# Sums and parts of y assigned to pairs of units by a planner, folds in place, and the last tile's y completed by DVE

## The diff under test

A planner, `plan()`, computes for each sum the pair in which it is due (6 pairs after its group's first pair for a quad group, 3 for an inner one), moves it to the next free pair, and then places the parts of y, each two pairs after the one before it or after its bank's last sum, or later where a pair is taken. `products` and `folds` are replaced by two rings: even units of a group go to `firsts` (seven groups deep), odd ones to `seconds` (three deep), and POOL adds `seconds` to `firsts` in place. In the last tile the first three parts of output half 1 are made in pairs 57, 59 and 61; both halves are copied out with the bias by ACT without the last bank, the parts of the last bank are made by themselves after the end, and DVE adds them to the copies. The quad loads of `x_quads` and the matrices are arranged in another order with the same sizes. The lists `DMA_GROUPS`, `HALVED` and `POOL_UNITS` are empty, so the branches for them do nothing.

```diff
-PRODUCT_RING = 3
-FOLD_RING = 4
+FIRST_RING = 7
+SECOND_RING = 3
+DMA_RING = 4
...
-VISITS = {g + (2 if kind == "in" else 4 if g + 1 in IN_GROUP else 3): g for g, (kind, a, u) in enumerate(GROUPS)}
-VISITS = dict(sorted(VISITS.items()))
-
-Y_AT = {27: (0, 0), 28: (0, 1), 29: (0, 2), 34: (0, 3), 35: (1, 0), 36: (1, 1), 37: (1, 2), 38: (1, 3)}
-SUM_ORDER = list(VISITS.values())
+DMA_GROUPS = ()
+HALVED = ()
+POOL_UNITS = ()
+
+LAG = {"pool": 6, "in": 3, "dma": 8, "halved": 8}
 LAST_UNFOLDED = (29, 30)
-
-
-def folded(t, g):
-    return GROUPS[g][0] == "quad" and not (t == TILES - 1 and g in LAST_UNFOLDED)
-
-
-FOLD_ORDER = [(t, g) for t in range(TILES) for g in range(G) if folded(t, g)]
-FOLD_AT = {tg: f for f, tg in enumerate(FOLD_ORDER)}
+HALF_OF = {g: h for pair in HALVED for h, g in enumerate(pair)}
+
+
+def plan():
+
+    due = []
+    for g, (kind, _, _) in enumerate(GROUPS):
+        if kind == "in":
+            due += [(2 * g + LAG["in"], ("sum", g, 0)), (2 * g + LAG["in"], ("sum", g, 1))]
+        elif g in HALF_OF:
+            if HALF_OF[g]:
+                due.append((2 * g + LAG["halved"], ("halved", *next(pair for pair in HALVED if g in pair))))
+        else:
+            due.append((2 * g + LAG["dma" if g in DMA_GROUPS else "pool"], ("sum", g, 0)))
+    slots, taken, last, groups, ends = {}, set(), 0, [], []
+
+    def put(at, item):
+        while at % (2 * G) in taken:
+            at += 1
+        taken.add(at % (2 * G))
+        slots[at] = item
+        return at
+
+    for at, item in sorted(due):
+        if item[0] == "halved" or item[2] == 0:
+            if groups and len(groups) % BANK_GROUPS == 0:
+                ends.append(last)
+                last += 1
+            groups += item[1:] if item[0] == "halved" else item[1:2]
+        last = put(max(at, last + 1), item)
+    ends.append(last)
+    at = 0
+    for o, k in [(0, 0), (0, 1), (0, 2), (0, 3), (1, 0), (1, 1), (1, 2), (1, 3)]:
+        at = put(max(at + 2, ends[k] + 2), ("y", o, k))
+    return dict(sorted(slots.items())), groups, ends
+
+
+SLOTS, SUM_ORDER, BANK_ENDS = plan()
+Y_ENDS = [max(at for at, item in SLOTS.items() if item[:2] == ("y", o)) for o in range(2)]
+
+LAST_Y = {57: 0, 59: 1, 61: 2}
+
+
+def tail(t, g):
+
+    return t == TILES - 1 and all(at >= 2 * G for at, item in SLOTS.items() if item[0] != "y" and g in item[1:3 if item[0] == "halved" else 2])
+
+
+def how_folded(t, g):
+    if GROUPS[g][0] == "in" or t == TILES - 1 and g in LAST_UNFOLDED:
+        return None
+    return "dma" if g in DMA_GROUPS and not tail(t, g) else "pool"
+
+
...
+POOL_FOLDS = [(t, g) for t in range(TILES) for g in range(G) if how_folded(t, g) == "pool"]
...
+        last_y = (y_ps[:, :], terms[(N * TILES - 3) % TERM_RING][:, 0, :])
+        last_y_sb = (y_sb[:, :], seconds[:, (G * TILES - 3) % SECOND_RING, 0, :COLS])
...
+        def home(t, g, i):
+
+            at = G * t + g
+            return (firsts[:, at % FIRST_RING], seconds[:, at % SECOND_RING])[i % 2][:, i // 2, :]
+
+        def wait_home(eng, t, g, i):
+
+            before = G * t + g - (FIRST_RING, SECOND_RING)[i % 2]
+            if before >= 0:
+                if i % 2 and how_folded(*divmod(before, G)):
+                    wait_second_added(eng, *divmod(before, G))
+                else:
+                    eng.wait_ge(groups_summed, summed(*divmod(before, G)))
+
...
+            sp.wait_ge(last_y_added, 1)
+            sp.dma_start(out[0, TILES - 1], last_y_sb[0]).then_inc(y_stored, 16)
...
             def sum_rows(t, g, c, rows, at, first):
 
                 s = SUM_ORDER.index(g)
                 r = 4 * (s % BANK_GROUPS)
-                slot = (G * t + g) % PRODUCT_RING
                 for q in range(4):
-                    kind = 0
-                    if folded(t, g):
-                        source = folds[rows, FOLD_AT[t, g] % FOLD_RING, q // 2, COLS * (q % 2):COLS * (q % 2) + COLS]
-                    elif GROUPS[g][0] == "quad":
-                        source = products[rows, slot, q // 2 * 2 + c, q % 2, :]
+                    if GROUPS[g][0] == "quad":
+                        kind, source = 0, home(t, g, q // 2 * 2 + c)[rows, COLS * (q % 2):COLS * (q % 2) + COLS]
                     else:
-                        source = products[rows, slot, q, c, :]
-                        kind = 1 + c
+                        kind, source = 1 + c, home(t, g, q)[rows, COLS * c:COLS * c + COLS]
...
-                elif k == BANKS - 1:
+                elif k == BANKS - (2 if t == TILES - 1 else 1):
                     mm.then_inc(y_ready, 1)
...
-            def y_part(o, k, to):
+            def last_part(o):
 
                 for q in range(4):
-                    mm = pe.matmul(to[32 * q:32 * q + 32], wt_sb[:, k, 128 * o + 32 * q:128 * o + 32 * q + 32],
-                                   pair_sums[:, k, :], start=k == 0, stop=False, tile_position=(0, 32 * q),
+                    mm = pe.matmul(last_y[o][32 * q:32 * q + 32], wt_sb[:, BANKS - 1, 128 * o + 32 * q:128 * o + 32 * q + 32],
+                                   pair_sums[:, BANKS - 1, :], start=True, stop=False, tile_position=(0, 32 * q),
                                    skip_group_check=True)
-                return mm
+                mm.then_inc(last_y_ready, 1)
 
             rounds = parts = 0
             for t in range(TILES):
                 for g in range(G):
                     wait_inputs(t, g)
-                    if (t, g) == (0, min(VISITS)):
-                        pe.wait_ge(consts_landed, 32)
-                    which = (t, VISITS[g]) if g in VISITS else (t - 1, VISITS.get(g + G))
-                    part = (t, *Y_AT[g]) if g in Y_AT else (t - 1, *Y_AT.get(g + G, ()))
-                    if which[0] < 0 or which[1] is None:
-                        two_units(t, g, 0, None, 0)
-                    else:
-                        two_units(t, g, 0, partial(half_sums, *which, 0), rounds % 2)
-                    if which[0] >= 0 and which[1] is not None and not folded(*which):
-                        two_units(t, g, 2, partial(half_sums, *which, 1), rounds % 2)
-                    elif part[0] >= 0 and len(part) == 3:
-                        two_units(t, g, 2, partial(half_y, *part), parts % 2)
-                    else:
-                        two_units(t, g, 2, None, 0)
+                    for i in (0, 2):
+                        at = 2 * g + i // 2
+                        of, item = (t, SLOTS[at]) if at in SLOTS else (t - 1, SLOTS.get(at + 2 * G))
+                        if t == TILES - 1 and at in LAST_Y:
+                            of, item = t, ("y", 1, LAST_Y[at])
+                        if (t, at) == (0, min(SLOTS)):
+                            pe.wait_ge(consts_landed, 32)
+                        if of < 0 or item is None:
+                            two_units(t, g, i, None, 0)
+                        elif item[0] == "sum":
+                            two_units(t, g, i, partial(half_sums, of, *item[1:]), rounds % 2)
+                        elif item[0] == "halved":
+                            two_units(t, g, i, partial(halved_sums, of, item[1:]), rounds % 2)
+                        else:
+                            two_units(t, g, i, partial(half_y, of, *item[1:]), parts % 2)
 
             last = TILES - 1
-            last_y = (y_ps[:, :], terms[(N * TILES - 3) % TERM_RING][:, 0, :])
-            sum_group(last, 28)
-            pe.wait_ge(products_ready, N * TILES - 2)
-            for k in range(BANKS - 1):
-                y_part(1, k, last_y[1])
-            sum_group(last, 29)
-            sum_group(last, 30)
+            for g in SUM_ORDER:
+                if tail(last, g):
+                    sum_group(last, g)
             pe.wait_ge(sums_saved, BANKS * TILES)
-            for o in range(2):
-                y_part(o, BANKS - 1, last_y[o]).then_inc(y_ready, 1)
+            pe.wait_ge(y_saved, 2 * TILES)
+            last_part(0)
+            last_part(1)
 
         @block.vector
         def _(dve):
             for t in range(TILES):
-                for g, (kind, a, u) in enumerate(GROUPS):
-                    if kind == "quad" and a == u + 1:
-                        dve.wait_ge(quad_landed[u], 16 * (t + 1))
-                    if kind == "in":
-                        dve.wait_ge(in_landed, 16 * (3 * t + a + 1))
-                    before = G * t + g - PRODUCT_RING
-                    if before >= 0:
-                        if folded(*divmod(before, G)):
-                            dve.wait_ge(folds_ready, FOLD_AT[divmod(before, G)] + 1)
-                        else:
-                            dve.wait_ge(groups_summed, summed(*divmod(before, G)))
+                for g in range(G):
+                    wait_factor(dve, t, g)
                     for i in range(GROUP):
-                        n = N * t + GROUP * g + i
-                        dve.wait_ge(terms_ready, n + 1)
```

(214 more changed lines are left out.)

29 lines of the change are left out of this document (18 added, 11 removed).

## The program it belongs to

```
rows, cols = np.triu_indices(num_fields, k=1)
p = feat_emb[:, rows, :]
q = feat_emb[:, cols, :]
pij = jnp.einsum('bpe,dpe,bpd->bp', p, kernel, q)
return pij @ W.T + b
```

## Where the time went without the edit

| | |
|---|---|
| median of 3 runs (lowest to highest) | 608.92 us (608.87 to 609.31) |
| the profiled execution | 609.27 us |
| its span | 607.4 us |
| PE busy | 597.1 us (98%) |
| DVE busy | 568.6 us (94%) |
| POOL busy | 503.1 us (83%) |
| ACT busy | 16.2 us (3%) |
| granted clock of PE, of full speed | 1.00 |
| chain that ended last | PE 98%, DMA 1%, ACT 1% |

### Profiler output for the unedited kernel

The page is one execution under the profiler, slowest core; times in us unless marked ns, Lnnn a source line. Parts: engine busy times, 40 slices in busy tenths (PEclk is TensorE's granted clock), DMA queues, the critical chain, the costliest instruction groups (busy, mean ns, idle before and its releaser), DMA issues.

```text
span 607.4 us, 22199 instructions
## 1 busy us (share of the span) xinstructions
PE 597.1 (98%) x10576; PEld 287.4 (47%) x10576; DVE 568.6 (94%) x496; ACT 16.2 (3%) x25; POOL 503.1 (83%) x114
## 2 busy tenths in 40 slices
PE   6999999999999999999999999999999999999997
PEld 1344444455455454445545545444445545444551
DVE  4999999999999999999999999999999899999982
ACT  0001000000000000000000000000000000000001
POOL 1979699889995979979999569996999677999680
PEclk9999999999999999999999999999999999999999
DMA  8994600163206150044310633006340245000000
GB/s 336 419 417 171 244 2 2 53 262 107 71 20 218 38 217 2 3 168 173 103 49 19 228 114 132 2 2 244 112 134 21 63 166 175 2 2 3 3 2 36
DMA packets 13482, 68.89 MB, mean 113 GB/s; under 512 B 1616, under 2 KB 1744, under 8 KB 11344
## 3 DMA queue, kind: packets, MB, share of 16 engines
q1 hardware_dynamic: 10368, 56.63, 25.8%
q10 hardware_dynamic: 3024, 10.84, 4.5%
HBM read 65.37 MB, written 2.10 MB: 111 GB/s over the span
## 4 chain that ended last, share of the span: by engine, by line
PE 98%; DMA 1%; ACT 1%; issue 0%; ACTq 0%
PE terms L247 78%; PE sums L277 16%; PE y_ps L315 4%; DMA k_sb<-in_k 1%; PE terms L344 0%; ACT L419 0%; ACT pair_sums L419 0%; PE y_ps L344 0%; ACT y_sb L423 0%; ACT products L423 0%; ACTq L425 0%; ACTq L422 0%; ACTq L418 0%
## 5 line engine op out<-in xcount | busy, mean ns | idle before, releaser
L247 PE MATMUL terms<-x_sb,k_sb 64*32 64x512 f32 x7936 | 588.0, 594 | 5.6 <-DMA k_sb<-in_k 5.4
L408 POOL TENSOR_TENSOR folds<-products 128x2048 f32<-128x2048 f32 x110 | 502.9, 4596 | 87.6 <-DVE products L398 86.8
L398 DVE TENSOR_TENSOR products<-terms,quad_x 128x1024 f32<-128x1024 f32 x448 | 514.5, 1215 | 26.2 <-PE terms L247 25.3
L247 PEld LDWEIGHTS terms<-x_sb,k_sb 64*32 64x32 f32 x7936 | 211.8, 106 | 234.0 <-issue 82.2
L277 PE MATMUL sums<-folds,sel_sb 64*32 64x512 f32 x1752 | 227.4, 589 | 0.5 <-ACT pair_sums L419 0.5
L277 PEld LDWEIGHTS sums<-folds,sel_sb 64*32 64x32 f32 x1752 | 55.9, 107 | 55.4 <-issue 29.8
L398 DVE TENSOR_TENSOR products<-terms,inner_x 128x1024 f32<-128x1024 f32 x48 | 55.5, 1217 | 1.6 <-PE terms L247 1.6
L315 PE MATMUL y_ps<-pair_sums,wt_sb 64*32 64x512 f32 x432 | 56.1, 589 | 0.0
L277 PE MATMUL sums<-products,sel_sb 64*32 64x512 f32 (+1 forms) x416 | 51.3, 589 | 0.0
L419 ACT COPY pair_sums<-sums 128x512 f32<-128x512 f32 x16 | 9.4, 586 | 451.9 <-PE sums L277 451.9
L277 PEld LDWEIGHTS sums<-products,sel_sb 64*32 64x32 f32 (+1 forms) x416 | 13.5, 107 | 12.4 <-issue 5.1
(11 more groups left out here) (1 smaller groups left out, 0.1 us busy)
## 6 DMA issues: line engine op xcount, KB each, us to landing
inner_x<-in_x_in SPq DMA_DIRECT2D x12, 2048.0 KB, 9.0
x_sb<-in_x SPq DMA_DIRECT2D x32, 512.0 KB, 9.2
quad_x<-in_x_quads SPq DMA_DIRECT2D x28, 512.0 KB, 4.0
k_sb<-in_k ACTq DMA_DIRECT2D x1, 1792.0 KB, 37.1
out_y<-y_sb ACTq DMA_DIRECT2D x7, 256.0 KB, 3.2
k_sb<-in_k ACTq DMA_DIRECT2D x1, 1536.0 KB, 30.7
k_sb<-in_k ACTq DMA_DIRECT2D x1, 1280.0 KB, 26.2
k_sb<-in_k ACTq DMA_DIRECT2D x4, 256.0 KB, 18.3
```

What stands on the lines that cost most here:

```text
L247: mm = pe.matmul(terms[n % TERM_RING][32 * q:32 * q + 32, h, :], k_sb[64 * h:64 * h + 64, at + 32 * q:at + 32 * q + 32], x_sb[64 * h:64 * ...
L398: nc.vector.tensor_tensor(products[:, (G * t + g) % PRODUCT_RING, i], terms[n % TERM_RING][:, :, :], xi, ALU.mult).then_inc(products_ready, 1)
L408: nc.gpsimd.tensor_tensor(folds[:, f % FOLD_RING], z[:, :, 0, :], z[:, :, 1, :], ALU.add).then_inc(folds_ready, 1)
```

## On the chip

The edit cost 0.74% of the run time.

The changed kernel takes 613.56 us (median, 613.29 to 614.04), the kernel before, on the same chip, 609.12 us (608.87 to 609.33). The ratio is 1.0074, 95% interval 1.0056 to 1.0091: slower by 4.4 us. The granted clock of PE is 1.00 in both. The profiled execution took 613.43 us, its span 611.5 us against 607.4.

A forecast was written before the change was run, and what follows sets the result against it. DVE and PE share the limit, DVE idling where loaded pairs follow each other without an empty one. 608.9 + 0.3 (three tiles) + 0.7 (end) = 609.9 us, no change; range 607.6 to 611.4.

The forecast's parts named there:

- what a run of loaded pairs costs: DVE idling in unbroken loaded pairs: some 0.35 us per pair past the second or third; an empty pair returns about 0.5.
- the run of six: Part of y at pair 23 joins the sums around the second inner group into six loaded pairs, about 1.3 us.
- The prediction's own two readings: Kernel before: 2.0 us for seven loaded pairs (groups 27 to 29), 3.7 us for thirteen (groups 3 to 9).
- the parts of y at pairs 39 and 53: Two of the three early parts of y in a tile, moved to these pairs: nearly free.
- Spreading the parts of y: Moves idle time, removes little: 6.7 us idle a tile against 6.6, perhaps +0.3 us over three tiles.
- The rings and the fold in place: POOL's folds keep their size and their place beside DVE.
- The last tile: Half 1's parts leave the tail (2.6 of 2.76 us) for pairs 57, 59, 61; loop ends about 2.7 later: zero.
- ACT's copy ahead of the last parts: Behind the last sums, PE waits for the 0.69 us copy of half 1 before its last parts: +0.7 us.

## Review

### Why the prediction was wrong

The forecast was 609.9 us, no change, in 607.6 to 611.4; measured were 613.56 against 609.12 us.

**The main cause.** A tile has 62 pairs of units, and 42 of them are loaded: PE makes a sum or a part of y beside their terms. The planner changes which pairs these are, and so makes runs of loaded pairs without an empty one between longer. It makes the two sums of an inner group (one that POOL does not fold) due 3 pairs after the group's first pair instead of 4, puts them into the first free pairs, and so places them right behind the sum ahead of them, with the next sum right behind: runs of three loaded pairs become runs of four, twice in a tile. A spread part of y, at pair 23, joins one of these runs with the sum at pair 22 to a run of six. In such a run a loaded pair takes PE 2.58 us, and DVE empties it in 2.27, so a longer run idles DVE longer. With the inner sums at 4 pairs again and the early parts of y back at the end of the first three tiles, the kernel took 609.77 us, so the choice of pairs costs 3.8 of the 4.4 us. The early inner sums weigh most: put back alone they gave 2.1 us (611.49), while the parts of y put back alone made it 1.3 us slower (614.83). That the length of the run does it, and not the early sum as such, was shown by one more sum: with the parts of y put back, the inner sums still early, and only the sum behind each inner group's sums made later, the runs are of three again, and the kernel took 610.46 us. A full tile is 148.77 us with the parts of y put back, 147.74 with the delayed sum, 147.74 with the inner sums late as well, and 147.62 in the kernel before.

**The step that failed: what a run of loaded pairs costs.** The prediction said that a run costs some 0.35 us for each pair past the second or third, so that short runs are nearly free. The slope was about right and the allowance was not there. Against 2.27 us a pair, the run of six in the changed kernel (pairs 22 to 27) costs DVE 1.6 us, that of four (48 to 51) 1.1, that of three (38 to 40) 0.85, and that of two (53 and 54) 0.5. That is about 0.3 us for every pair of a run, the first ones included; only a pair with empty ones on both sides is free. The prediction's own two readings, 2.0 us for a run of seven and 3.7 us for one of thirteen, are 0.29 and 0.28 us a pair and leave no room for an allowance. In the changed kernel the step from the first loaded pair of a run to the second costs about 0.5 us in every run, and the later steps cost between 0.1 and 0.5: a third sum behind two adds 0.1, so a run of three sums costs 0.6 us (pairs 26 to 28 in the kernel before), and a fourth adds 0.5.

**The places it was applied to.** The prediction found the run of six and priced it at 1.3 us, where it cost 1.6. It called the parts of y at pairs 39 and 53 nearly free; those places cost 0.85 and 0.5 us. It did not name the run of four at pairs 48 to 51, 0.5 us more than the run of three before. Against this stood 1.5 us gained at the end of the tile: the run of seven there cost 2.1 us, close to the 2.0 it had read, and 0.5 of it came back at pairs 53 and 54. It summed to 0.1 us a tile and 0.3 us for three tiles; measured were 1.0 us for a full tile, and 2.9 us at the start of the last one. That is 2.6 of the 3.1 us by which the span was missed (4.1 us longer, where 1.0 was forecast).

**Spreading the parts of y**, from the end of the tile to pairs 23, 39 and 53, moves idle time and removes little: that was right in size while the inner sums are early, but 0.16 us a tile were saved (148.77 us bunched, 148.61 spread) where 0.1 more was forecast. With the inner sums late the spread costs 0.5 us a tile (147.74 bunched, 148.20 spread).

**The rings and the fold in place** were called neutral, and were nearly: 4596 ns a fold in both kernels, and a tile of 147.74 us against 147.62 with the pairs loaded as before.

**The last tile** was forecast at zero before the copy of ACT, from the move of three parts of y into its loop: the loop 2.7 us longer, the tail 2.6 shorter. With the three parts alone put back behind the last unit the kernel took 614.37 us against 613.56, so the move gains 0.8 us; counted from the first unit of the last tile the loop is 2.1 us longer by it and the tail 2.6 shorter, a gain of 0.5. What the forecast left out is that the last tile has the longer runs too: with the three parts put back it is still 1.0 us longer than before from its first to its last unit, as the other tiles are. With the parts in the loop it is 2.8 us longer: 1.1 us at pairs 22 to 28, 0.9 at 38 to 40, 0.5 at 48 to 52, and the rest behind them.

**ACT's copy ahead of the last parts** was forecast at 0.7 us, and is: with ACT's two copies exchanged PE waited 0.70 us in place of 1.39.

What stays open: why a third sum in a run adds 0.1 us and a fourth 0.5, and why a run of three with a part of y between two sums costs 0.85 us where one of three sums costs 0.6. No run here tried it.

### What to carry to other kernels

Where two engines are nearly matched, judge a schedule by its runs: ask how long the slower engine of each stretch is the slower one without a break, and count from the first item of the run, since the buffers between them may hold less lead than their number suggests: here a run of two pairs already cost 0.5 us. A planner that puts an item into the first free place packs items that are due together; a place one further on, with an empty one between, was worth 4.4 us here (614.83 to 610.46 us), with the parts of y where they had been. An engine that is "98% busy" before and after says nothing of this; the starts of the other engine's instructions at the same units in both traces show it to a tenth of a microsecond.

### What was not expected of the hardware

Three slots of `terms`, into which PE writes and from which DVE reads, looked like a lead of two units, 2.27 us of DVE's work, and PE's deficit of 0.31 us for each pair that carries a sum like something that such a lead absorbs for several pairs. DVE waited 0.42 us at the second such pair of a run already. The idle time also comes unevenly: in a run of four sums it was 0.42, none and 0.42 us at pairs 49, 50 and 51, with PE's pairs 2.35 and 2.80 us apart. Why they alternate was not tried.
